# Routed experts by sorted token tiles in a four-layer, one-core kernel

## The chip, the cores and the metric

One core of a Trainium2 chip runs the whole program. The metric is the device time of one execution in microseconds, the median of several runs. Everything is float32 (some selections are float32r).

## What is computed

Eight sequences of 256 tokens, 128 features each, pass eight steps, each followed by a residual add and a layer norm:

```
x = LN(x + linear attention)              # l0
x = LN(x + MoE, top 1 of 8 experts)       # l1: relu(x w1[e] + b1[e]) w2[e] + b2[e], hidden 512
x = LN(x + attention, 16 heads, rope)     # l2
x = LN(x + two local-attention layers)    # l3
x = LN(x + Taylor linear attention)       # l4
x = LN(x + ternary feed-forward)          # l5
x = LN(x + cumulative cosine attention)   # l6
x = LN(x + shared expert + top 2 of 8)    # l7: silu(x Wg) * (x Wu) Wd, hidden 256
```

In l1 a token uses one expert, in l7 the shared one and two of eight, weighted by the sigmoids of their logits. The reference computes every expert on every token and masks the results.

## The kernel before, in words

The sequences go through in four turns (TURNS) of two streams, s = 0 and 1. PLAN (line 225) lists the stages of a turn, and `weave` (230) writes each engine's program out by merging the two streams' steps in the order of their planned times. The order on each engine is fixed, and engines meet through semaphores.

The token tile of a stream is `x[s]`, two halves of 128 tokens. A stage begins with `transpose_x` (525) into PSUM and a copy by ScalarE to `xT[s]` (`keep_xT`, 1163); it ends with the statistics (`spreads`, 1517), the power -0.5 on GpSimd (`rsqrt`, 2123) and `normed` (1528).

**l1** (`pe_l1`, 566): logits and route; then for each of the eight experts four up-products of 128 x 128 weights by 256 tokens, relu half on ScalarE (1174) and half on VectorE (`l1_relu`), eight down-products of 128 tokens, and a masked add on VectorE (`l1_add`, 1606). **l7** (`l7`, 954) does the same for nine experts with two hidden blocks, gate and up side by side: four up-products of 256 tokens, silu on ScalarE (1369), product on VectorE (`l7_gate`, 1930), four down-products, weighted add (1940). `l7_route` (from 1910) finds the two largest of eight by a sigmoid (1361), a maximum and its index.

The weights of l1 and l5 share `region_a`, those of l3 and l7 share `region_b`. SyncE's queue (470 to 507) loads each again in each turn when both streams have left the stage before, one large DMA each, and stores a sequence and loads the next one at the end of a turn.

**l2** matters to the change through GpSimd: `l2_prepare` (2127) clears `at_v` and adds a bias; VectorE's `l2_vals` (1654) writes into `at_v` after it, and PE's head selection waits for that. GpSimd takes its work in a fixed order too (`pool_l0` to `pool_l7`).

VectorE's program starts with eight products that build `xpos` (1507), after which `x_ready` is raised (1513), for which PE's first transpose waits.

Of the kernel before, what the change touches and what calls it, by code (L numbers as in the profile page):

```python
# [26 lines left out]
D = 128  # L27
# [23 lines left out]
def columns(parts):  # L51
# [9 lines left out]
    ("l1_gate", E0), ("l1_gb", E0), ("l1_eb", E0), ("l1_b1", E0 * 4), ("l1_b2", D),  # L61
    ("l3_scale", 2 * 4 * 64),
# [25 lines left out]

def shape_constants():
# [38 lines left out]
    put("xpos", x)  # L128
# [5 lines left out]
    put("ones", np.ones((128, 256)))  # L134
    put("rows8", (p[:, None] == (p // 32 * 32 + DH1)[None, :]))
    put("rows16", (p[:, None] == (p // 32 * 32 + DH2)[None, :]))
# [13 lines left out]
    return c, cr  # L150
# [5 lines left out]
    "pe_input": ("l0_qkv", "l1_lg", "l2_ct", "l3_qkv", "l4_p", "l6_qk", "l7_lg"),  # L156
    "pe_second": ("l0_kv", "l1_mTp", "l2_kp", "l3_tp", "l4_hs", "l5_yd", "l6_dn"),
    "pe_hidden": ("l1_z", "l3_z", "l5_z", "l7_z"),
# [8 lines left out]
    "pe_output": ("l0_out", "l1_y", "l2_y", "l3_y", "l4_y", "l6_yd", "l7_y"),  # L167
    "act_moved": ("l0_v_in", "l1_mT", "l2_cts", "l3_vin", "l4_oin", "l6_csd"),
    "act_stack": ("st_in", "l3_te", "l4_stin", "l5_sg", "l6_va"),
    "act_hidden": ("l1_ha", "l3_gld", "l5_h1", "l7_sg"),  # L170
    "act_probs": ("l2_p", "l3_e", "l4_sq", "l5_h2"),
    "act_out": ("l2_ob", "l3_ot", "l6_ot", "l7_pr"),
    "act_squares": ("l3_sqd",),
    "act_normedT": ("l3_hnTd",),
    "dve_first": ("l0_qk", "l1_mask", "l2_split", "l3_ss", "l4_ss", "l6_pr", "l7_lgb"),
    "dve_second": ("l0_kvs_in", "l1_hd", "l2_vs", "l3_qnd", "l4_xnd", "l5_h0", "l6_qkd", "l7_h"),
    "dve_sums": ("l1_acc", "l3_on", "l4_hsd", "l7_acc"),
# [18 lines left out]
class Track:  # L196

    def __init__(self, new, name, before=0):  # L200
        self.before = before
        self.sems = [new(f"{name}_{s}") for s in range(STREAMS)]
        self.total = 0


class Signal:


    def __init__(self, track, per_turn=1):
        self.track, self.offset, self.per_turn = track, track.total, per_turn  # L210
        track.total += per_turn
# [4 lines left out]
    def at(self, turn, k=0):  # L216

        return turn * self.track.total + (self.track.before + self.offset + k + 1)
# [3 lines left out]
X_OF = [-1, 0, 1, 2, 6, 7, 8, 9, 10]  # L222

L1_END, L2_HEADS, L2_END, L3_HEADS, L6_HEADS, L7_END = 31.5, 13, 38, 16, 11, 27
PLAN = (("l0", 0, 12), ("l1", 1, 35), ("l2", 2, 50), ("l3a", 3, 50, 0), ("l3f", 4, 15, 0), ("l3a", 3, 50, 1), ("l3f", 4, 15, 1),
        ("l4", 5, 34), ("l5", 6, 27), ("l6", 7, 52), ("l7", 8, 30))
# [3 lines left out]
def weave(turn, stages):  # L230

    def stream(s):
        begin = LAG * s
        for turn[s] in range(TURNS):
            for _, which, length, *layer in PLAN:
# [4 lines left out]
    going = [stream(s) for s in range(STREAMS)]  # L242
# [10 lines left out]
def build(nc, x_in, small_in, l1_in, l3_in, l5_in, l7_in, const_in, constr_in, out):  # L253
    with ExitStack() as ctx:
# [8 lines left out]
        def signal(name, per_turn=1, before=0):  # L263
# [3 lines left out]
            return Signal(tracks[at], per_turn)  # L267
# [6 lines left out]
        region_a = sb("region_a", [128, N_REGION_A])  # L274
        region_b = sb("region_b", [128, N_REGION_B])
# [19 lines left out]
        x = [sb(f"x{s}", [128, 2, D]) for s in S2]  # L295
# [38 lines left out]
        ex_h = [view(s, 0, 2, 4, 256) for s in S2]  # L334
# [48 lines left out]
        s_small, s_const, s_stage, s_zero, s_zd = (sem(n) for n in ("s_small", "s_const", "s_stage", "s_zero", "s_zd"))  # L383
        s_constr, s_xpos = sem("s_constr"), sem("s_xpos")
        s_wa, s_wb = sem("s_wa"), sem("s_wb")
        x_in_done, out_done = signal("x_in", 16), signal("out_done", 16)
        settled = {}
        chain = {e: sem(f"{e}_link") for e in ("act", "dve", "pool")}
        n_x = X_OF[-1] + 1
        n_ln = 10  # L390
        var_ready, rstd_ready = signal("var_ready", n_ln), signal("rstd_ready", n_ln)
        x_ready = signal("x_ready", n_x, before=1)
        xTp, xT_ready = signal("xTp", n_x), signal("xT_ready", n_x)

# [3 lines left out]
        l1_lg, l1_mask, l1_mTp, l1_mT = (signal(n) for n in ("l1_lg", "l1_mask", "l1_mTp", "l1_mT"))  # L398
        l1_z, l1_ha, l1_hd = signal("l1_z", 16), signal("l1_ha", 8), signal("l1_hd", 8)
        l1_y, l1_acc = signal("l1_y", 9), signal("l1_acc", 9)  # L400
# [29 lines left out]
        l7_lg, l7_lgb, l7_pr = (signal(n) for n in ("l7_lg", "l7_lgb", "l7_pr"))  # L430
        l7_z, l7_sg, l7_h = signal("l7_z", 18), signal("l7_sg", 18), signal("l7_h", 18)
        l7_y, l7_acc = signal("l7_y", 9), signal("l7_acc", 9)
# [38 lines left out]
        def _(sp):  # L471
# [3 lines left out]
            sp.dma_start(region_b[:, 0:N_CONSTR], constr_in).then_inc(s_stage, 16)  # L475

            def load_x(turn, s):
                sp.dma_start(x[s][:, :, :], x_in[2 * turn + s, :, :].rearrange("(t p) d -> p t d", p=128)).then_inc(x_in_done[s], 16)
# [3 lines left out]
            sp.dma_start(region_a[:, 0:N_L1W], l1_in).then_inc(s_wa, 16)  # L482
            sp.dma_start(small[:, N_FIRST:], small_in[:, N_FIRST:]).then_inc(s_small, 16)
            sp.wait_ge(s_constr, 1)
            for c in range(TURNS):
                for s in S2:
                    sp.wait_ge(x_ready[s], x_ready.at(c, -1))
                sp.dma_start(region_b[:, 0:2 * N_L3W], l3_in).then_inc(s_wb, 16)
                for s in S2:
                    sp.wait_ge(x_ready[s], x_ready.at(c, X_OF[2]))  # L490
                sp.dma_start(region_a[:, 0:N_L5W], l5_in).then_inc(s_wa, 16)
                for s in S2:
                    sp.wait_ge(x_ready[s], x_ready.at(c, X_OF[4]))
                sp.dma_start(region_b[:, 0:N_L7W], l7_in).then_inc(s_wb, 16)
                if c + 1 < TURNS:
                    for s in S2:
                        sp.wait_ge(x_ready[s], x_ready.at(c, X_OF[6]))
                    sp.dma_start(region_a[:, 0:N_L1W], l1_in).then_inc(s_wa, 16)
                for s in S2:
                    sp.wait_ge(x_ready[s], x_ready.at(c, n_x - 1))  # L500
                    sp.dma_start(out[2 * c + s, :, :].rearrange("(t p) d -> p t d", p=128), x[s][:, :, :]
                                 ).then_inc(out_done[s], 16)
                    if c + 1 < TURNS:
                        sp.wait_ge(out_done[s], out_done.at(c, 15))
                        load_x(c + 1, s)
            for s in S2:
                sp.wait_ge(out_done[s], out_done.at(TURNS - 1, 15))


        n_wa = 32  # L510
        n_wb = 32
# [3 lines left out]
        def _(pe):  # L515
# [3 lines left out]
            pe.wait_ge(s_zd, 1)  # L519
# [5 lines left out]
            def transpose_x(s, k, src=x, ready=None):  # L525
# [3 lines left out]
                if k == 0:  # L529
                    pe.wait_ge(x_in_done[s], x_in_done.at(turn[s], 15))  # L530
                    pe.wait_ge(x_ready[s], x_ready.at(turn[s], -1))
                else:
                    pe.wait_ge(x_ready[s], x_ready.at(turn[s], k - 1))
                for t in range(2):
                    ins = pe.transpose(P[s][0][:, 128 * t:128 * t + 128], src[s][:, t, :], ident)  # L535
# [5 lines left out]
            def l0_project(s):  # L541
                ins = mm(P[s][1][:, 0:256], W("l0_w", 0, 128), xT[s][:, :])
# [18 lines left out]
            def l1_logits(s):  # L561
                for t in range(2):
                    ins = mm(P[s][3][:, 8 * t:8 * t + 8], xT[s][:, 128 * t:128 * t + 128], W("l1_gate"))
                ins.then_inc(l1_lg[s], 1)

            def pe_l1(s):
# [1777 lines left out]
```

## Time and profile before

| what | value |
|---|---|
| median of 3 runs | 2146.6 us (2145.1 to 2147.09) |
| the profiled execution | 2146.59 us, its span 2144.8 us |
| busy, share of span | PE 81%, PE weight load 67%, VectorE 52%, ScalarE 44%, GpSimd 14% |
| mean granted TensorE clock | 0.876 of full |
| DMA | 65.15 MB, mean 30 GB/s |

The span is the profiled execution's from first to last instruction. The clock is a share of TensorE's full 2.4 GHz. Lines of the profile carry the line number in the kernel, the engine, the operation, output and input names and sizes, and a count ("x8").

### The profile page before, as it was taken

Reading aid. Unit: us, or ns where it says so; the run is one execution under the profiler, and the core shown is the slowest. Engines: PE = TensorE matmul, PEld = TensorE weight load, DVE = VectorE, ACT = ScalarE, POOL = GpSimd, SP = SyncE. Lnnn points to the kernel's source line nnn. Section 1 sums busy time; section 2 is a strip of 40 time slices with the busy share of each in tenths; the row PEclk is TensorE's granted clock in tenths of the full one; section 3 lists DMA queues with packets and bytes.
Section 4 is the critical chain, followed back from the end, with each engine's and each line's share of the span. In section 5 each row is a group of like instructions: output and inputs, shape, how many; then the busy total and the mean of one; then the engine's idle time right before and its main releaser. Section 6 shows DMA issues by size and latency. Waiting matters only on the chain.

```text
span 2144.8 us, 31155 instructions
## 1 busy us (share of the span) xinstructions
PE 1739.7 (81%) x11536; PEld 1437.3 (67%) x11536; DVE 1121.4 (52%) x3260; ACT 934.8 (44%) x2592; POOL 302.0 (14%) x295
## 2 busy tenths in 40 slices
PE   5986977989798697797978968778897896877888
PEld 5864756768686475575867746657686774665768
DVE  4466573155446657325545565732554557663255
ACT  1263564353216456435322545642532255564353
POOL 0004041000000413100000041310000004221000
PEclk9997988989798898798979889879897988987989
DMA  6100001010110000101011000010101100001000
GB/s 252 52 4 1 1 1 67 1 79 1 70 55 1 1 1 1 67 1 79 1 70 55 1 1 1 1 67 1 79 1 70 55 1 1 1 1 67 1 1 6
DMA packets 7382, 65.15 MB, mean 30 GB/s; under 512 B 576, under 2 KB 4672, under 8 KB 4800
## 3 DMA queue, kind: packets, MB, share of 16 engines
q1 hardware_dynamic: 7232, 63.17, 7.5%
q8 instruction: 92, 1.51, 0.3%
q14 instruction: 58, 0.48, 0.1%
HBM read 62.12 MB, written 1.05 MB: 29 GB/s over the span
## 4 chain that ended last, share of the span: by engine, by line
PE 67%; DVE 21%; ACT 6%; issue 3%; POOL 1%; DMA 1%; DVEq 0%; SPq 0%; POOLq 0%; ACTq 0%
PE P L523 62%; DVE scr L453 3%; DVE tiny L1667 2%; PE P L761 2%; ACT scr L1309 1%; DVE stats L1520 1%; DVE x L1532 1%; DVE scr L1732 1%; POOL rstd L2125 1%; PE P L743 1%; PE P L535 1%; ACT opr L1208 1%; DVE scr L1739 1%; DVE scr L1717 1%; DVE tiny L1698 1%
## 5 line engine op out<-in xcount | busy, mean ns | idle before, releaser
L2125 POOL TENSOR_TENSOR rstd<-ve,const 128x2 f32<-128x2 f32 x80 | 56.8, 709 | 1427.5 <-DVE ve L1526 1417.9
L523 PE MATMUL P<-scr 128*32 128x256 f32 (+4 forms) x2112 | 217.8, 347 | 16.6 <-ACT scr L1309 8.2
L523 PE MATMUL P<-opr 128*128 128x256 f32 (+1 forms) x896 | 188.8, 327 | 42.6 <-ACT opr L1215 29.7
L523 PEld LDWEIGHTS P<-opr 128*128 128x128 f32 x896 | 154.1, 222 | 70.0 <-issue 56.7
L523 PEld LDWEIGHTS P<-scr 128*128 128x128 f32 (+2 forms) x2112 | 162.2, 156 | 55.0 <-issue 13.1
L523 PE MATMUL P<-xT,region_a 128*128 128x256 f32 x640 | 162.7, 405 | 0.0
L535 PE MATMUL P<-const,x 128*128 128x128 f32 x160 | 41.1, 348 | 126.9 <-DVE x L1532 79.8
L1749 DVE CUSTOM_DVE_ANT_0 scr<-P,const,tiny 128x128 f32<-128x128 f32 (+1 forms) x256 | 96.4, 415 | 85.4 <-PE P L523 84.7
L523 PEld LDWEIGHTS P<-region_a,scr 128*128 128x128 f32 x1152 | 138.7, 192 | 3.3
L523 PE MATMUL P<-xT,region_b 128*128 128x256 f32 x576 | 140.6, 400 | 0.0
L523 PE MATMUL P<-region_a,scr 128*128 128x128 f32 x1152 | 139.6, 275 | 0.0
L523 PEld LDWEIGHTS P<-xT,region_a 128*128 128x128 f32 x640 | 126.0, 205 | 16.8
L1271 ACT ACTIVATE scr<-scr,tiny 128x128 f32<-128x128 f32 (+1 forms) x256 | 114.3, 448 | 52.4 <-DVE tiny L1749 50.5
L523 PE MATMUL P<-region_b,shT 128*128 128x512 f32 x192 | 104.5, 689 | 32.2 <-DVE scr L1717 23.1
L523 PE MATMUL P<-opr,constr 128*128 128x256 f32 x512 | 108.4, 305 | 21.3 <-DVE scr L1658 20.7
L523 PE MATMUL P<-scr,qTm 128*128 128x128 f32 (+1 forms) x512 | 117.8, 364 | 8.4 <-ACT scr L1263 8.4
L523 PEld LDWEIGHTS P<-region_b,scr 128*128 128x128 f32 (+1 forms) x1024 | 121.8, 191 | 3.6 <-issue 0.9
L523 PE MATMUL P<-region_b,scr 128*128 128x128 f32 (+1 forms) x1024 | 123.9, 276 | 0.2
L523 PEld LDWEIGHTS P<-xT,region_b 128*128 128x128 f32 x576 | 113.3, 202 | 15.1
L2139 POOL TENSOR_TENSOR tiny<-tiny,const 128x8 f32<-128x8 f32 (+1 forms) x48 | 107.9, 2258 | 89.2 <-DVE tiny L1704 89.2
L1181 ACT ACTIVATE scr<-P,small 128x256 f32<-128x256 f32 x128 | 53.8, 471 | 149.1 <-PE P L523 148.5
L535 PEld LDWEIGHTS P<-const,x 128*128 128x128 f32 x160 | 19.2, 162 | 143.4 <-DVE x L1532 79.1
(196 smaller groups left out, 3370.7 us busy)
## 6 DMA issues: line engine op xcount, KB each, us to landing
region_a<-in_l SPq DMA_DIRECT2D x4, 4096.0 KB, 12.2
region_b<-in_l SPq DMA_DIRECT2D x4, 3456.0 KB, 11.0
region_b<-in_l SPq DMA_DIRECT2D x4, 3114.0 KB, 11.1
region_a<-in_l SPq DMA_DIRECT2D x4, 2816.0 KB, 9.8
small<-in_small SPq DMA_DIRECT2D x1, 2588.0 KB, 23.7
const<-in_const SPq DMA_DIRECT2D x1, 1304.5 KB, 6.6
region_b<-in_constr SPq DMA_DIRECT2D x1, 1280.0 KB, 9.3
x<-in_x SPq DMA_DIRECT2D x8, 128.0 KB, 2.2
```

The lines of the kernel that those rows point to most:

```text
L453: ins = engine.tensor_tensor(b[:, :, k, :], q[:, :, 1 - k, :], sin, ALU.mult)
L523: return pe.matmul(out_, lhsT, rhs, start=start, stop=stop)
L535: ins = pe.transpose(P[s][0][:, 128 * t:128 * t + 128], src[s][:, t, :], ident)
L743: ins = pe.transpose(P[s][3][:, 256 * k + 128 * t:256 * k + 128 * t + 128], l3_tok[s][:, k, t, 128 * p:128 * p + 128], ident)
L761: ins = pe.transpose(P[s][h % 2][:, 128 * b:128 * b + 128], l3_sm[s][:, h % 2, 128 * b:128 * b + 128], ident)
L1181: ins = nc.scalar.activation(ex_h[s][:, e % 2, f, :], P[s][2 * e % 3][:, 256 * f:256 * f + 256], ACT.Relu, bias=W("l1_b1", 4 * e + f, 4 * ...
L1208: nc.scalar.mul(qmask[s][i], f32(qst[s]), C(name, i, i + 1)).then_inc(done[s], 1)
L1271: ins = nc.scalar.activation(b, b, ACT.Exp, scale=-1.0, bias=tiny[s][:, a + t:a + t + 1], accum_out=tiny[s][:, 128 + 8 * t + h:129 + 8 * t ...
L1667: v.tensor_reduce(m_tok[s][:, :, j], P[s][0][:, :].rearrange("p (t k) -> p t k", t=2), X, ALU.max).then_inc(l2_su[s], 1)
L1749: ins = v.tensor_tensor_reduce(l3_sm[s][:, h % 2, lo:hi], P[s][h % 2][:, lo:hi], C("band", lo, hi), inverses(s, t, 0)[:, h:h + 1], 3.0e38, ...
L2125: g.tensor_tensor(rstd[s][:, :], ve[s][:, :], C("mhalf", 0, 2), ALU.pow).then_inc(rstd_ready[s], 1)
L2139: g.tensor_tensor(tiny[s][:, 32 + a:32 + b], tiny[s][:, a:b], C("mhalf", 0, b - a), ALU.pow).then_inc(l3_rn[s], 1)
```

## The change

The program is cut in three parts, each over all four turns. `x` becomes eight tiles that stay in SBUF (all loaded at the start). Part 1 is l0 and the routing of l1 (`r1`). Part 2 is l2 to l6 and the routing of l7 (`r7`). Part 3 is the shared expert (`s7`), whose output is kept in `acc`. The routed experts run between part 1 and part 2 (jobs 0 and 1) and after part 3 (jobs 2 and 3):

```
+JOBS = ((1, (0,)), (1, (1, 2, 3)), (7, (0, 1, 2)), (7, (3,)))
+CHOICES = {1: 1, 7: 2}
+GROUPS = [CHOICES[m] * 4 * len(turns) for m, turns in JOBS]
+TILES = [n + 7 for n in GROUPS]
+RING1, RING7 = 4, 4
```

So GROUPS is 4, 12, 24, 8 blocks of 128 rows and TILES 11, 19, 31, 15. A sort gives each chosen row a place, so that each expert's rows start at a multiple of 128. Seven spare tiles cover the padding, and all of them are computed always. In order for job n:

- PE `ranks(n)`: two products with a triangle and with ones over the masks (8 columns a group). VectorE `sort(n)`: some 20 small operations on 8 to 248 columns, giving `place` (a row's place) and `expert` (a tile's expert). It stands after the routing of the last turn of the job, so `sort(0)` and `sort(2)` stand before the next turn.
- GpSimd `scatter(n)`: one indirect DMA for each group, 128 rows of 512 B from `x` to `sorted_in[n]` in HBM (cleared at the start by 11 DMAs). SyncE `load_sorted(n)` brings it into SBUF.
- For each tile: SyncE reads the expert's number into a register and loads that expert's weights; PE, ScalarE and VectorE compute; SyncE stores the tile to `sorted_out[n]`.
- GpSimd `collect(n)`: one indirect DMA for each group back; VectorE `gather(n)`: sum (job 0, 1: with x; job 2, 3: with `acc`, two shares) and statistics; GpSimd `job_norm(n)`; VectorE `gathered(n)`: the norm.

SyncE's queue:

```
+            def load_expert(n, i):
+                moe, g = JOBS[n][0], FIRST_TILE[n] + i
+                slots = len(ring[moe])
...
+                if use >= slots:
+                    sp.wait_ge(s_y_in if moe == 1 else s_y, g - slots + 1)
+                e = sp.value_load(expert[0:1, g:g + 1], min_val=0, max_val=7)
+                if moe == 1:
+                    sp.dma_start(ring[1][use % slots], l1_in[bass.ds(e, 1), :, :].rearrange("o p f -> p (o f)")
...
+            def two_jobs(a, ahead, at):
...
+                for k, (n, i) in enumerate(tiles):
+                    store(n, i)
+                    if k + ahead < len(tiles):
+                        load_expert(*tiles[k + ahead])
+                    if k == at:
+                        load_sorted(a + 1)
```

A load is 128 rows of 1156 numbers (578 KB; l1, its biases with it) or of 768 (384 KB; l7). A store is 64 KB. PE's loop over the tiles of a job, where `up` is four products of 128 x 128 by 128 tokens and `down` four (l1) or two (l7):

```
+                for i in range(T + 1):
+                    if i < T:
+                        up(i)
+                        if i % 4 == 1 and i + 3 < T:
+                            turned(i // 4 + 1)
+                    if i:
+                        down(i - 1)
...
+            stages = (pe_l0, pe_r1, pe_l2, pe_l3a, pe_l3f, pe_l4, pe_l5, pe_l6, pe_r7, pe_s7)
+            weave(turn, stages, 0)
...
+            job(0)
+            job(1)
+            pe.wait_ge(s_y_in, FIRST_TILE[2])
+            weave(turn, stages, 1)
+            weave(turn, stages, 2)
...
+            job(2)
+            job(3)
```

In `job`, `up(i)` waits until tile i - 2's hidden values are made; `turned` transposes four tiles of tokens. For l1 ScalarE makes two hidden blocks by relu and VectorE the other two and the output with its bias; for l7 ScalarE does one silu of 256 columns and the copy of the output, VectorE one product of 256 columns.

GpSimd and VectorE at the joins:

```
+            def pool_r7(s):
+                yield 5
+                if s == 1 and job_of(7, turn[s]) is not None:
+                    scatter(job_of(7, turn[s]))
...
+            weave(turn, stages, 0)
+            collect(0)
+            job_norm(0)
+            weave(turn, stages, 1, (later(1, 5),))
+            weave(turn, stages, 2)
+            collect(2)
+            job_norm(2)
+            collect(3)
+            job_norm(3)
```

VectorE does `gather(0)` inside job 1, `gather(1)` inside l2 of turn 0 of part 2, and after job 3 `gather(2)`, `gathered(2)`, `gather(3)`, `gathered(3)`. The weights of l3, l5 and the shared expert are each loaded once. `xpos` is built from a staging load of 1792 KB that also holds the float32r selections (1280 KB before).

## Rows read from the trace of the kernel before

**Rows 1.** The page: busy time by engine, and the chain that ended last by engine
```profile
PE 1739.7 (81%) x11536; PEld 1437.3 (67%) x11536; DVE 1121.4 (52%) x3260; ACT 934.8 (44%) x2592; POOL 302.0 (14%) x295
...
PE 67%; DVE 21%; ACT 6%; issue 3%; POOL 1%; DMA 1%; DVEq 0%; SPq 0%; POOLq 0%; ACTq 0%
```

**Rows 2.** Busy time by stretch, turn 1: l0, l1, l2-l6, l7, turn change
```profile
core 0: us, PE busy (x) PEld busy (x) DVE busy (x) ACT busy (x) POOL busy (x), PEclk, DMA share, GB/s
...
549.00:567.00 18.00, 10.28 (x36) 7.46 (x36) 8.08 (x30) 4.25 (x10) 1.42 (x2) 0.59 0.48 184
567.00:631.00 64.00, 60.87 (x407) 56.71 (x406) 29.50 (x106) 14.53 (x35) 1.37 (x2) 0.97 0.00 1
631.00:1020.00 389.00, 310.70 (x2144) 247.60 (x2144) 209.29 (x562) 193.91 (x558) 69.89 (x65) 0.86 0.07 28
1020.00:1077.00 57.00, 52.57 (x300) 47.57 (x300) 31.40 (x114) 21.10 (x45) 1.82 (x4) 0.93 0.00 1
1077.00:1084.00 7.00, 1.53 (x5) 1.10 (x6) 0.48 (x2) 0.49 (x2) 0.10 (x1) 0.50 0.47 132
```

**Rows 3.** Busy time by stretch: one expert of l1, one of l7, both streams
```profile
582.49:589.52 7.03, 7.03 (x50) 6.62 (x49) 2.88 (x8) 1.68 (x6) 0.00 (x0) 1.00 0.00 0
...
1043.17:1048.41 5.24, 5.24 (x34) 4.83 (x33) 3.41 (x11) 1.54 (x4) 0.00 (x0) 1.00 0.01 3
```

**Rows 4.** The DMAs: issues with size and median us to landing
```profile
region_a<-in_l SPq DMA_DIRECT2D x4, 4096.0 KB, 12.2
...
x<-in_x SPq DMA_DIRECT2D x8, 128.0 KB, 2.2
out<-x SPq DMA_DIRECT2D x8, 128.0 KB, 1.9
small<-in_small SPq DMA_DIRECT2D x1, 540.0 KB, 3.9
```

**Rows 5.** The DMAs, from 24 to 32 us: what the engines moved
```profile
DMA packets 162, 3.43 MB, mean 428 GB/s; under 512 B 16, under 2 KB 16, under 8 KB 16
```

**Rows 6.** The timeline: an issue by SyncE at the turn change
```profile
545.90 0.38 SPq L478 DMA_DIRECT2D x<-in_x  x1
```

**Rows 7.** The timeline, start of the kernel
```profile
10.96 2.42 POOL L2118 CAST constr<-region_b 128x2560 fp32r<-128x2560 f32 x1 [2.62 <-DMA region_b<-in_constr]
...
14.35 1.09 PE L535 MATMUL P<-const,x 128*128 128x128 f32 x4 [14.35 <-DVEq L1513]
```

**Rows 8.** Groups by line and form: busy us, mean ns of one
```profile
L1595 DVE TENSOR_SCALAR scr<-P,small 128x256 f32<-128x256 f32 x128 | 56.1, 479 | 107.6 <-PE P L523 107.4
...
L1930 DVE TENSOR_TENSOR scr<-P,scr 128x256 f32<-128x256 f32 x144 | 58.5, 422 | 62.7 <-ACT scr L1369 62.6
...
L1369 ACT ACTIVATE scr<-P 128x256 f32<-128x256 f32 x144 | 54.1, 385 | 109.3 <-PE P L523 102.7 <-DVE scr L1930 6.6
...
L1532 DVE TENSOR_SCALAR x<-res,mv,rstd 128x128 f32<-128x128 f32 x128 | 42.7, 403 | 9.3 <-POOL rstd L2125 9.3
...
L1606 DVE SCALAR_TENSOR_TENSOR res<-P,tiny,res 128x128 f32<-128x128 f32 x112 | 33.9, 344 | 20.6 <-PE P L523 20.6
...
L1704 DVE TENSOR_SCALAR tiny<-tiny 128x8 f32<-128x8 f32 x32 | 7.3, 228 | 1.1
...
L1871 DVE TENSOR_TENSOR_SCAN scr<-const,scr 128x256 f32<-128x256 f32 x8 | 5.5, 692 | 29.0 <-ACT scr L1345 29.0
```

**Rows 9.** The timeline, routing of l7: table load, maximum, last mask
```profile
1035.36 1.28 ACT L1361 ACT_TABLE_LOAD   x1
...
1036.11 0.23 DVE L1910 MAX8 tiny<-tiny 128x8 f32<-128x8 f32 x2
...
1037.90 0.17 DVE L1924 TENSOR_TENSOR tiny<-tiny 128x16 f32<-128x16 f32 x1
```

**Rows 10.** The timeline, start of l2: GpSimd's first step and VectorE's values
```profile
631.02 0.72 POOL L2130 TENSOR_TENSOR scr<-x,small 128x256 f32<-128x256 f32 x1
...
644.63 0.48 DVE L1658 TENSOR_TENSOR scr<-P,small 128x128 f32<-128x128 f32 x2
```

More of the change, by code:

```diff
@@ L489, in _ @@
[L489 to L507, printed above, removed]
@@ new lines, in pe_r1, with ranks @@
+                ins.then_inc(r1_lg[s], 1)
+                yield 5
+                if s == 1 and job_of(1, turn[s]) is not None:
+                    ranks(job_of(1, turn[s]))
+            def ranks(n):
+                m, turns = JOBS[n]
+                for s in S2:
+                    pe.wait_ge(routed[m][s], routed[m].at(turns[-1]))
+                c = GROUPS[n] * 8
+                for at, tri in ((0, C("tri", 0, 128)), (256, C("tri", 128, 256))):
+                    ins = mm(B[6][:, at:at + c].rearrange("p (k g e) -> p k g e", k=CHOICES[m], e=8), tri, choices(n))
+                ins.then_inc(s_ranks, 1)
@@ new lines, in gathered @@
+            def gathered(n):
+                m, turns = JOBS[n]
+                dve.wait_ge(s_rstd, n + 1)
+                done = x1 if m == 1 else x7
+                for i, (t, s) in enumerate((t, s) for t in turns for s in S2):
+                    for h in range(2):
+                        ins = v.tensor_scalar(x[2 * t + s][:, h, :], got[n][:, 2 * i + h, :], lnm[:, 2 * i + h, 0:1],
+                                              lnv[:, 12 + 2 * i + h:13 + 2 * i + h], ALU.subtract, ALU.mult)
+                    ins.then_inc(done[s], 1)
@@ L2096, in dve_l6, with dve_r7, dve_s7, later @@
                 yield L6_HEADS + 2 * H3 + 8
-                normed(s, 8)
-            def dve_l7(s):
-                yield from l7(s)
-                yield L7_END
-                spreads(s)
-                yield L7_END + 2
-                normed(s, 9)
-            weave(turn, (dve_l0, dve_l1, dve_l2, dve_l3a, dve_l3f, dve_l4, dve_l5, dve_l6, dve_l7))
+                normed(s, 7)
+            def dve_r7(s):
+                yield 2
+                r7_choose(s)
+                yield 5
+                if s == 1 and job_of(7, turn[s]) is not None:
+                    sort(job_of(7, turn[s]))
+            def dve_s7(s):
+                for f in range(2):
+                    yield 3 + f
+                    s7_gate(s, f)
+                yield 6
+                s7_add(s)
+            def later(n, at):
+                for _ in gather(n):
+                    yield at
+                    at += 1.5
+                yield at + 3
+                gathered(n)
+            def both(n, last):
+                sums, half = gather(last), TILES[n] // 2
+                for i in job(n):
+                    if i >= half:
+                        next(sums, None)
+                    if i == half + 7:
+                        gathered(last)
+            stages = (dve_l0, dve_r1, dve_l2, dve_l3a, dve_l3f, dve_l4, dve_l5, dve_l6, dve_r7, dve_s7)
+            weave(turn, stages, 0)
+            for _ in job(0):
+                pass
+            both(1, 0)
+            weave(turn, stages, 1, (later(1, 20),))
+            weave(turn, stages, 2)
+            for _ in job(2):
+                pass
+            for _ in job(3):
+                pass
+            for _ in gather(2):
+                pass
+            gathered(2)
+            for _ in gather(3):
+                pass
+            gathered(3)
         @block.gpsimd
```

869 lines of the change are left out of this document (527 added, 342 removed).

## The prediction

> **What bounds the kernel now.** I read the page first: TensorE (PE) is busy for 81% of the span and carries 67% of the chain that ended last; VectorE carries 21% [rows 1]. That is an average over stages, so the second view is busy time by stretch for one turn [rows 2]: l0 takes 18 us, l1 64, l2 to l6 389, l7 57, the turn change 7. In l1 PE is busy for 60.87 of 64 us and in l7 for 52.57 of 57; both run at 0.93 or more of the full clock. These stages are bound by matmuls, and four turns of both are 4 x (64 + 57) = 484 us of 2144.8. In l2 to l6 PE is busy for 310.70 of 389 us at a clock of 0.86, with waits on the other engines between. The third view cuts out one expert for both streams [rows 3]: 7.03 us in l1, 5.24 in l7, PE never idle. In l1 that is 8 up-products of 256 tokens and 16 down-products of 128, so 32 units of 128x128 weights by 128 tokens, 0.22 us each; l7's 24 units give 0.218. DMA, lastly, is nearly free: weights come in large pieces while something else runs.
>
> **The change part by part.** The profiled execution took 2146.59 us, its span 2144.8, so 1.8 lie outside; it is the median of the runs shown (2146.6) to the first decimal. I add up the new span stage by stage.
>
> *Tiles.* The routed work falls from 16 groups x 8 units x 8 experts to 30 tiles x 8 units in l1, and in l7 to 46 tiles x 6 units plus a shared expert. PE alone would need 8 x 0.22 = 1.76 us a tile in l1 and 6 x 0.218 = 1.31 in l7, plus some 0.12 for transposes. But every tile now fetches its own weights through a ring of four, and SyncE's queue does it behind the store. Slot k frees when tile k's output has been copied, which is one `up`, one `down` and a copy after the start of `up(k+1)`: 0.88 + 0.88 + 0.45 = 2.2 us in l1 (copy and wake bounded by [rows 8], 0.344 and 0.385, plus about 0.1). Then SyncE issues the store, 0.38 [rows 6], reads the expert's number (no row shows such a read: nothing at the low end, the 2.2 us of a small load from HBM [rows 4] at the high end; I take 0.7, as it moves four bytes and not 128 KB) and issues the load, which lands 3.9 us after its issue for 540 KB [rows 4], so 4.0 for 578 KB and, at 428 GB/s [rows 5], 3.5 for 384. With 0.1 for the wake that is L = 5.2 us in l1 and 4.7 in l7. Those weights are wanted three tiles after `up(k+1)`, so three periods last 2.2 + 5.2 = 7.4: **2.5 us a tile in l1**. In l7 (0.88 + 0.44 + some 0.6) + 4.7 = 6.6 gives 2.2; I take **2.3**, since a PE with gaps has run at 0.86 [rows 2]. Jobs 0 and 1 then last 30 x 2.5 + 6 for filling and draining two jobs = 81; jobs 2 and 3 46 x 2.3 + 5 = 111. The bytes are no bound: 642 KB a tile in l1 take 1.5 us at that rate.
>
> *Start and part 1.* `xpos` now waits for a staging load of 1792 KB for 1280, 1.2 us at 428 GB/s behind the landing at 10.96 [rows 7]; PE began at 14.35 [rows 7], now 15.5. The seven other loads of `x`, the clearing and the rest of the weights lie under part 1. l0 with routing: 18 us a turn [rows 2] (the wait for the second `x`, 2.2, goes, the routing's transpose, copy and logits come), 72. `sort(0)` is some 21 operations between 0.228 and 0.692 each [rows 8], mostly short: 6 us on VectorE in front of turn 1. GpSimd's `scatter(0)` stands before turn 1's `l0_ones`: 4 indirect DMAs. **An indirect DMA** is in no row. Low end 0.4 of GpSimd's time (SyncE's issue, [rows 6]), high end 2.2 (each waits out a small load, [rows 4]); they are of this size and queued without waiting, so I take the middle, 1.3. Turn 1 loses 6 + 3 = 9 in all. After turn 3: routes 4.6 (two streams of 2.0 [rows 9] and their bias), `ranks` 0.5, `sort(1)` 6: 11. Part 1 ends at 15.5 + 72 + 9 + 11 = 107.5, the jobs at 188.5. `scatter(1)`, 12 x 1.3, and its load are covered by job 0's 28 us; `gather(0)` by job 1.
>
> *Part 2.* 4 x 389 = 1556 stays [rows 2]. Each turn gets `r7` without an expert stage around it: transpose, copy and logits 1.6, bias 0.2, table load and sigmoid 1.5 and 2.0 from maximum to mask [rows 9], and the second stream's sigmoid, behind which ScalarE holds l2's copy of `xT`: 6 a turn, 24. `gather(1)` and `gathered(1)` put 6 x 1.5 + 12 x 0.4 [rows 8] = 13.8 us on VectorE inside l2 of turn 0, which is half busy there: 6. The dearest place is **turn 3**: GpSimd writes out 24 indirect DMAs of `scatter(2)` before `l2_prepare`. `at_v` is cleared first thing in l2 [rows 10] and wanted 13.6 us later. Now the sort (7) is done some 16 us after l6's end, the scatter at 16 + 31 = 47, `l2_prepare` at 49, where about 21 would do: 28, and 5 more for VectorE behind the sort, 33. Part 2: 1556 + 24 + 6 + 33 = 1619, to 1807.5.
>
> *Part 3 and the jobs.* Rest of the last route 2, ranks and `sort(3)` 7, shared expert 24 units x 0.218 = 5.2 a turn for both streams and a handoff, 6.5 x 4 = 26: 35, to 1842.5. Jobs 2 and 3: 1953.5. `collect(2)`, 24 x 1.3 + 2.2 = 33, fits under job 3 (15 x 2.3 = 34.5), barely.
>
> *Tail.* VectorE alone does `gather(2)`: 6 steps of four products-and-sums at 0.344 and four small ones at 0.228 [rows 8], 2.3 each: 14. GpSimd's `collect(3)` stands behind `job_norm(2)`: 0.7 + 8 x 1.3 + 2.2 = 13.3. Then `gather(3)` 4.6, the norm 2, stores 3. Tail 37: span 1990.5, **time 1992 us**, 7% less.
>
> *A rule weighed.* The row of 428 GB/s [rows 5] is for three loads queued at once. The Trainium skill, DMA: Bandwidth & Descriptors, section Bandwidth, advises at least 1 MiB a DMA for 75% of the peak and lists 0.95 us for 64 KB and 6.15 for 1 MB. It speaks against this change. An estimate by its table, interpolated, is 3.8 us for a load of l1, 2.7 for one of l7, 0.95 for a store; if they did not overlap, 4.8 and 3.6 a tile, and 2121 in all. The sum here goes by the landings [rows 4]. The trace agrees with it only in part: the Trainium skill has 341 GB/s for 1 MB, and the queued loads moved 428.
>
> **The rivals.**
> (a) *PE-bound tiles.* The read is nearly free or landings shorter when nothing else moves, and the ring keeps ahead: 1.9 and 1.5 us a tile, 30 x 0.6 + 46 x 0.8 = 55 less, of which 9 come back as `collect(2)` outlasts a job 3 of 22 us. **1946**. For it: at the rate of [rows 5] the bytes need only 1.5 us a tile.
> (b) *Dearer queues.* Indirect DMAs at the high end, 2.2: scatter(2) +22, scatter(0) +4, collect(2) out from under job 3 +19, collect(3) +7: 2044; with the register read at 2.2 as well, half a microsecond more on 76 tiles, 2082.
> (c) *The slow clock.* Gaps between tiles let PE's clock fall to its lower level, as it does where PE is busy for half the time (0.59 in l0 [rows 2], against 1.00 with PE full [rows 3]). Then 8 and 6 units of 0.44 with transposes bind, 3.75 and 2.87 a tile: +37 +26, **2055**.
> (d) *Slower than before: GpSimd's queue.* One mechanism: an indirect DMA of 128 rows holds GpSimd for the time p. It is exposed in turn 3's l2 (24), in the two last collections (24 less cover, and 8), in turn 1 (4) and, above 1.6, in front of job 1 (12): some 72 us for each microsecond of p. The gain of 154 is gone at p = 3.6; at p = 4 the time is 2180. Against it: it is nearly twice the dearest small DMA shown.
> (e) *Loads one after another*, if the queue took up a load only after the last transfer's landing: a tile costs 4.0 + 1.9 (l1) and 3.5 + 1.9 (l7) [rows 4], 3.4 and 3.1 more: 2237. Against it: 428 GB/s with loads queued [rows 5]. This would be the Trainium skill's batching rule (DMA: Bandwidth & Descriptors, Bandwidth) at its worst.
> That the change doesn't do what it says can't be here: the 76 tiles are computed whatever the routing.
>
> **How the numbers follow.** Forecast 0.44; (a) 0.22; (b) 0.19; (c) 0.07; (d) 0.05; (e) 0.03. The range reaches from a little below (a) to the far end of (b) and holds (c): 1935 to 2080. Faster by over 0.2% (about what a measurement of this kernel can tell) is everything but (d) and (e): 0.92; 0.01 for within 0.2%, 0.07 for slower.
>
> **What would show each step.** In the profile after: tile periods of 2.5 and 2.3 us with PE's weight loads waiting for the DMA of the ring (right) or for activations ((a)); the granted clock in the job stretches; in the last l2, VectorE's values waiting for GpSimd's memset for some 28 us; GpSimd's spacing of indirect DMAs, 1.3; part 2 of 389 us a turn plus 6; a tail of 37 us after the last `down`. Wrong would be a kept stage that is not 389 us, or a ring read that costs several microseconds.

## The result, and the profile after

The changed kernel takes 2018.19 us (2016.48 to 2022.16), the kernel before beside it 2146.22: ratio 0.9406 (95% 0.939 to 0.9423), 128 us or 6% faster. The forecast was 1992, 26 us too low, inside its range. A second measurement of the same kernel gave 2023.43 (2014.97 to 2029.33), ratio 0.9424: it spreads more than the kernel before, and the edits below are read against the mean of both ratios, 0.9415.

The page of the changed kernel, busy time by engine, queues, and the chain that ended last by engine; it answers to [rows 1]:

```profile
PE 1490.2 (74%) x10068; PEld 1203.7 (60%) x10068; DVE 1007.9 (50%) x2968; ACT 871.9 (43%) x2493; POOL 390.0 (19%) x379
...
DMA packets 45354, 73.00 MB, mean 36 GB/s; under 512 B 4576, under 2 KB 31584, under 8 KB 44704
...
PE 52%; DVE 22%; ACT 7%; issue 7%; POOL 5%; DMA 5%; SPq 2%; DVEq 0%; POOLq 0%
```

TensorE's busy time fell by 250 us, but only 128 came off the clock. The chain says where the rest went: DMA, GpSimd, the engines' own issue and SyncE's queue, together 5% of the chain before, are 19% now. The mean rate of the DMAs says nothing: 36 GB/s over the span are mostly the start and two stretches of over 200.

Busy time by stretch, against [rows 2]: part 1; jobs 0 and 1; turns 0 to 3 of part 2; the last route, sort and shared expert; jobs 2 and 3; tail.

```profile
core 0: us, PE busy (x) PEld busy (x) DVE busy (x) ACT busy (x) POOL busy (x), PEclk, DMA share, GB/s
16.00:105.00 89.00, 54.09 (x195) 43.49 (x196) 52.87 (x263) 14.44 (x44) 10.60 (x18) 0.66 0.49 167
105.00:192.00 87.00, 63.93 (x498) 59.83 (x498) 30.19 (x106) 21.72 (x67) 16.77 (x18) 0.95 0.74 226
192.00:602.00 410.00, 310.96 (x2146) 247.40 (x2146) 218.80 (x605) 194.52 (x559) 85.27 (x79) 0.85 0.03 10
602.00:1001.00 399.00, 316.67 (x2156) 251.44 (x2156) 212.47 (x590) 197.45 (x564) 69.99 (x64) 0.85 0.00 1
1001.00:1396.00 395.00, 314.96 (x2156) 250.37 (x2156) 211.48 (x590) 196.96 (x564) 68.94 (x63) 0.85 0.00 1
1396.00:1826.00 430.00, 318.78 (x2160) 253.58 (x2160) 218.12 (x609) 197.97 (x565) 93.41 (x88) 0.82 0.04 13
1826.00:1866.00 40.00, 31.55 (x162) 26.17 (x162) 17.31 (x72) 12.57 (x31) 7.77 (x8) 0.83 0.04 14
1866.00:1975.00 109.00, 77.45 (x590) 70.22 (x590) 19.40 (x46) 35.01 (x103) 22.71 (x24) 0.98 0.69 203
1975.00:2016.00 41.00, 0.68 (x4) 0.52 (x4) 20.45 (x83) 0.27 (x1) 11.16 (x10) 0.56 0.15 42
```

Set against the ledger of the prediction: part 1 ends at 105 (107.5 forecast), jobs 0 and 1 take 87 (81). A turn is cut where GpSimd prepares the next l2, some 4 us before the routing is through; so cut, the forecast (389, 6 for each routing, 6 for the gather in turn 0, 33 for the scatter in turn 3) was 397 for turn 0, 395 for turn 1, 821 for turns 2 and 3 together and 41 for part 3 with the last routing. They took 410, 399, 825 and 40. Jobs 2 and 3 took 110 to the last product at 1975.9 (111), the tail 41 (37). Half of the error is turn 0.

The cut at 105 us hides two errors of opposite sign. The ledger has TensorE wait for `sort(1)` (6 us) before job 0, but job 0 doesn't need it: TensorE transposed the first tiles at 100.8 us, while VectorE's sort ended at 105.1. From 100.8 on, jobs 0 and 1 took 91 us, 10 more than forecast.

*The tiles.* SyncE's queue in job 0:

```profile
144.06 0.32 SPq L597 DMA_DIRECT2D sorted_out<-scr  x1
145.15 0.34 SPq L584 DMA_DIRECT2D region<-in_l  x1
...
155.22 0.32 SPq L597 DMA_DIRECT2D sorted_out<-scr  x1
156.30 0.34 SPq L584 DMA_DIRECT2D region<-in_l  x1
```

Between the two stores lie four tiles and 11.16 us, 2.8 us a tile. Store end to load start is 145.15 - 144.38 = 0.77: the register read lies there (0.7 taken; a run below takes it out). The issues with their landings, and what the engines moved from 150 to 180 us, show the term that was off:

```profile
region<-in_l SPq DMA_DIRECT2D x47, 384.0 KB, 3.9
region<-in_l SPq DMA_DIRECT2D x30, 578.0 KB, 5.0
sorted_out<-scr SPq DMA_DIRECT2D x76, 64.0 KB, 3.2
```

```profile
DMA packets 3216, 7.32 MB, mean 244 GB/s; under 512 B 384, under 2 KB 1792, under 8 KB 3213
```

An l1 load lands after 5.0 us (the median of all thirty), not 4.0; an l7 load after 3.9, not 3.5.

*Turn 0.* VectorE, then TensorE, at the start of part 2 (the bracket is the idle time before, and what ended it):

```profile
210.37 0.94 POOL L2459 DMA_INDIRECT region<-sorted_out,place  x1 [0.30 <-issue]
212.91 0.42 DVE L1846 TENSOR_TENSOR region<-region,x 128x256 f32<-128x256 f32 x1 [21.08 <-DMA region<-sorted_out,place]
218.59 0.76 DVE L1896 TENSOR_TENSOR opr<-scr,opr 128x256 fp32r<-128x256 f32 x2
...
219.86 1.35 PEld L640 LDWEIGHTS P<-opr,constr 128*128 128x128 f32 x6 [20.01 <-DVE opr L1896]
```

VectorE's first act in turn 0 is to wait 21 us for `collect(1)`, the last of whose twelve indirect DMAs is issued at 210.37; l2's own work stands behind, and TensorE stands still for 20. The prediction had `gather(1)` inside l2, "which is half busy there".

*Turn 3.* The waits from 1396 to 1450 us (who waited <- for what: total, times, longest), and GpSimd's queue there:

```profile
POOL sorted_in L2449 <- DVE expert L1801: 16.4, 1, 16.4
...
DVE scr L1909 <- POOL scr L2395: 27.5, 1, 27.5
```

```profile
1412.08 1.08 POOL L2449 DMA_INDIRECT sorted_in<-x,place  x1 [16.39 <-DVE expert L1801]
1413.46 0.97 POOL L2449 DMA_INDIRECT sorted_in<-x,place  x1 [0.30 <-issue]
...
1441.26 0.96 POOL L2449 DMA_INDIRECT sorted_in<-x,place  x1 [0.30 <-issue]
...
1444.03 0.15 POOL L2395 MEMSET scr<- 128x32 f32 x1 [0.15 <-POOL scr L2393]
```

The 24 indirect DMAs stand between the sort and the memset that l2 wants: VectorE waits 27.5 us (28 forecast), TensorE behind it 31.6, and the DMAs come every 1.26 us (1.3).

### The profile page after: what moved, and what is told of

It reads as the page before. It is cut to its first block, busy times and chain, and to the rows that moved or that the text cites. A ratio compares the mean times of both kernels' runs of the same rounds, so it can differ in the third digit from the quotient of the medians.

```text
span 2016.7 us, 28287 instructions
## 1 busy us (share of the span) xinstructions
PE 1490.2 (74%) x10068; PEld 1203.7 (60%) x10068; DVE 1007.9 (50%) x2968; ACT 871.9 (43%) x2493; POOL 390.0 (19%) x379
## 4 chain that ended last, share of the span: by engine, by line
PE 52%; DVE 22%; ACT 7%; issue 7%; POOL 5%; DMA 5%; SPq 2%; DVEq 0%; POOLq 0%
PE P L640 47%; DMA region<-in_l 3%; DVE scr L531 3%; DVE tiny L1918 3%; PE P L895 2%; POOL region L2459 2%; ACT scr L1473 1%; POOL sorted_in L2449 1%; DVE scr L1983 1%; PE P L877 1%; ACT opr L1372 1%; POOL rstd L2384 1%; DVE scr L1990 1%; PE P L652 1%; DVE scr L1968 1%
## 5 line engine op out<-in xcount | busy, mean ns | idle before, releaser
L640 PE MATMUL P<-scr,region 128*128 128x128 f32 (+2 forms) x1312 | 259.7, 354 | 55.5 <-DMA region<-in_l 33.3
L640 PEld LDWEIGHTS P<-scr,region 128*128 128x128 f32 (+1 forms) x1312 | 218.3, 201 | 94.1 <-DMA region<-in_l 41.1
L640 PE MATMUL P<-scr 128*128 128x64 f32 (+4 forms) x2112 | 219.2, 348 | 18.5 <-ACT scr L1473 8.2
L640 PE MATMUL P<-opr,constr 128*128 128x256 f32 x512 | 110.9, 312 | 66.4 <-DVE scr L1909 65.7
L640 PE MATMUL P<-region,scr 128*128 128x128 f32 (+1 forms) x1064 | 137.2, 277 | 2.7 <-DVE scr L2176 1.6
L640 PEld LDWEIGHTS P<-region,scr 128*128 128x128 f32 (+1 forms) x1064 | 129.0, 193 | 5.6 <-DVE scr L2176 3.2
L640 PEld LDWEIGHTS P<-opr,constr 128*128 128x128 f32 x512 | 90.8, 218 | 68.6 <-DVE opr L1896 35.4
L640 PE MATMUL P<-region,shT 128*128 128x512 f32 x192 | 106.5, 697 | 33.9 <-DVE scr L1968 24.8
L877 PE MATMUL P<-const,scr 128*128 128x128 f32 x256 | 44.8, 312 | 87.3 <-DVE scr L1990 87.3
L1918 DVE TENSOR_REDUCE tiny<-P 128x2 f32<-128x512 f32 x128 | 87.5, 692 | 41.2 <-PE P L640 39.8
L640 PEld LDWEIGHTS P<-region,shT 128*128 128x128 f32 x192 | 38.2, 214 | 94.9 <-DVE scr L1968 41.6
```

What stands on the lines that cost most here:

```text
L640: return pe.matmul(out_, lhsT, rhs, start=start, stop=stop)
L877: ins = pe.transpose(P[s][3][:, 256 * k + 128 * t:256 * k + 128 * t + 128], l3_tok[s][:, k, t, 128 * p:128 * p + 128], ident)
L1918: v.tensor_reduce(m_tok[s][:, :, j], P[s][0][:, :].rearrange("p (t k) -> p t k", t=2), X, ALU.max).then_inc(l2_su[s], 1)
```

## The experiments

Ten runs were made: the changed kernel again, eight kernels with one edit each, and one with five edits together. "Fewer" and "less" are against the mean ratio of 0.9415 unless said otherwise.

### The losses, one at a time

**The changed kernel again.**

> The changed kernel unchanged, as the measure for the three beside it: 2018 us, ratio to the kernel before 0.94.

2023.43, ratio 0.9424 (0.9393 to 0.9455). Between the two profiled executions turns 1 and 2 of part 2 agree to 0.1 us (399.3 and 399.4, 442.6 and 442.7, from one preparation of l2 to the next). The stages that wait for DMAs don't: jobs 0 and 1 took 84.2 and 89.0 us from the first store to the last, jobs 2 and 3 took 106.5 and 109.4 from the first store to the last product, turn 0 408.7 and 411.7. So a gain inside part 2 can be read to a few tenths, one in the jobs only to some 3 to 5 us.

**The gather behind l2's first steps.** VectorE takes up `gather(1)` only after the place given to it in the weave.

```
             def later(n, at):
+                yield at
                 for _ in gather(n):
```

> VectorE's first step of the summing of job 1 is put 20 units into l2 of turn 0 instead of in front of it. Theory: VectorE's 21.1 us wait for the collection stands on the path of that turn, so turn 0 of part 2 falls from 410 us to some 394 and the time by 15 us, to 2003. Rival (the turn is long because VectorE has 14 us more to do): 410 stays and the time moves by less than 3 us.

2004.51, ratio 0.934 (0.9324 to 0.9356): 0.0075 less, 16 us. Turn 0, from one preparation of l2 to the next, took 392.6 us where it had been 408.7. TensorE's waits from 188 to 235 us are short ones now; the 20 are gone:

```profile
PE P L640 <- DVE scr L1909: 4.1, 2, 2.2
PE P L797 <- DVE tiny L1918: 3.1, 2, 2.7
```

So the loss in turn 0 is where the first step is written, not the work of the gather.

**l2's preparation ahead of the scatter in turn 3.**

```
                 l2_prepare(s)
+                if s == 1 and turn[s] and job_of(7, turn[s] - 1) is not None:
+                    yield 1
+                    scatter(job_of(7, turn[s] - 1))
                 yield L2_END + 9
...
-                if s == 1 and job_of(7, turn[s]) is not None:
+                if s == 1 and turn[s] == TURNS - 1:
                     scatter(job_of(7, turn[s]))
```

> GpSimd prepares l2 of the last turn for both streams before it writes the 24 indirect DMAs of job 2. Theory: VectorE's 27.5 us wait for that preparation is wholly on the path; the last turn falls from 430 us to some 403 and the time by 27, to 1991. Rival (the path then waits for the next GpSimd step or VectorE's sort): less than 10 us.

1986.79, ratio 0.9261 (0.9245 to 0.9276): 0.0154, 33 us, and this alone passes the forecast. GpSimd's queue:

```profile
1396.37 0.15 POOL L2395 MEMSET scr<- 128x32 f32 x1 [0.15 <-POOL scr L2393]
1410.21 1.08 POOL L2449 DMA_INDIRECT sorted_in<-x,place  x1 [13.69 <-DVE expert L1801]
```

The same 24 DMAs at the same spacing stand behind l2's memset and cost nothing that shows: the loss was the order in one queue, not the DMAs. The sort stands where it stood on VectorE, and yet all 33 us came back; the 27 expected was VectorE's wait alone.

**The load ahead of the store** in SyncE's loop over the tiles.

```
-                    store(n, i)
                     if k + ahead < len(tiles):
                         load_expert(*tiles[k + ahead])
+                    store(n, i)
```

> SyncE issues a tile's weight load before the store of the tile's output instead of after it. Theory (the ring's latency sets the period, a third of it for each period): 0.32 us of issue less in l1 and 0.32 plus the wait for the output copy in l7, so periods of 2.65 and 2.15 in place of 2.8 and 2.4, 3 + 9 = 12 us less, 2006. Rival (PE or its helpers bind, or the transfers' bytes): no change within 3 us.

2015.76, ratio 0.9402 (0.9387 to 0.9418): 3 us below the mean of the changed kernel's two and no different from the first, while 12 were expected. By the total the rival has it, but the trace shows the theory at work and the gain spent elsewhere. Jobs 2 and 3 took 100.0 us from the first store to the last product, 6.5 less than in the changed kernel's first profile and 9.4 less than in its second (9 expected). The tail took 45.9 us where it had been 40.8 and 40.4: `gather(2)` now waits 5.0 us for `collect(2)`, which the longer job 3 had hidden (a wait of 0.15). Jobs 0 and 1 took 82.6 us from first to last store (84.2 and 89.0; 3 less expected), with landings of 5.1 us.

**No register read.** `e` is `i % 8`, and the two loads below (not shown) take their rows at that fixed place; the output isn't the reference's.

```
-                e = sp.value_load(expert[0:1, g:g + 1], min_val=0, max_val=7)
+                e = i % 8
```

> The expert of a tile is taken from the tile's number modulo 8, not from the sorted table, so SyncE reads no register; the output is not the reference's. Theory: 0.77 us between store and load become some 0.1, the ring's loop is shorter by 0.65 and the period by a third of that, 0.22: 76 x 0.22 = 17 us less, 2001. Rival (the read is hidden): no change.

2010.02, ratio 0.9362 (0.9347 to 0.9378): 0.0053, 11 us of the 17 expected. SyncE's queue:

```profile
144.01 0.32 SPq L597 DMA_DIRECT2D sorted_out<-scr  x1
144.37 0.43 SPq L584 DMA_DIRECT2D region<-in_l  x1
```

Store to load is 0.04 now instead of 0.77 (the read is real), but the load's own issue takes 0.43 for 0.34, and the loads land after 4.1 and 5.1 us for 3.9 and 5.0. Jobs 2 and 3 took 98.7 us, 7.8 less than in the first profile (10 expected), and the tail 43.1, 2.3 more, for `gather(2)` waits 2.3 us for `collect(2)`.

### What the tiles wait for

**No reloads.** The weights of the first four tiles of each pair of jobs serve all.

```
                 if use >= slots:
-                    sp.wait_ge(s_y_in if moe == 1 else s_y, g - slots + 1)
+                    return
...
-                    pe.wait_ge(s_expert[m][(g - first) % slots], 16 * ((g - first) // slots + 1))
+                    pe.wait_ge(s_expert[m][(g - first) % slots], 16)
```

> Only the first four tiles of each routed stage load weights; the others use them again, so the output is not the reference's. Theory: tiles fall to what PE and its helpers need, 1.9 to 2.0 us in l1 and 1.5 to 1.6 in l7 against 2.8 and 2.4: 30 x 0.85 + 46 x 0.85 = 64 us less, of which some 8 come back in the collection of job 2, which outlasts a shorter job 3: 1962. Rival (PE, ScalarE or VectorE bind already): less than 15 us.

1963.36, ratio 0.9148 (0.9132 to 0.9163): 0.0267, 57 us (1962 was expected). That is what loading the experts' weights tile by tile, the register reads with it, costs in the time; the tiles themselves shrank by more. Jobs 2 and 3 from the first store on:

```profile
1845.00:1910.00 65.00, 63.25 (x561) 62.49 (x559) 18.69 (x44) 33.27 (x98) 16.17 (x18) 1.00 0.29 77
```

66 us to the last product for 46 tiles where it was 107, TensorE full. The tail grew from 41 to 51, since `collect(2)` no longer fits under job 3: `gather(2)` waits 10.7 us for it.

**Eight slots in l1, six in l7.** The four and two more slots lie in the regions of the weights that a pair of jobs doesn't use; l3's weights are loaded behind job 1 for that.

```
-RING1, RING7 = 4, 4
+RING1, RING7 = 8, 6
...
             two_jobs(0, RING1, 4)
+            sp.dma_start(l3_weights, l3_in).then_inc(s_w3, 16)
```

> Eight weight slots in l1 and six in l7 for four, with the same loads. Theory (latency, not bytes): seven tiles cover a loop of 8.5 us, five tiles one of 7, so both periods fall to the floor of the run without reloads, and job 1 waits some 5 us for its sorted rows: 1970. Rival (bytes: 642 and 448 KB a tile at the 309 GB/s that the engines give when they are full): periods of 2.1 and 1.5, 21 + 41 - 13 = 49 us less, 1969; if the small packets cost more when the queue is full, 2.4 and 2.0, 1988.

1982.6, ratio 0.9237 (0.9221 to 0.9252): 0.0178, 38 us. What the engines moved from 140 to 160 us, and the landings:

```profile
DMA packets 3110, 6.98 MB, mean 349 GB/s; under 512 B 396, under 2 KB 1749, under 8 KB 3107
```

```profile
region<-in_l SPq DMA_DIRECT2D x47, 384.0 KB, 4.0
region<-in_l SPq DMA_DIRECT2D x30, 578.0 KB, 6.0
```

With more loads in flight the engines move 349 GB/s instead of 244, and each l1 load lands later: a landing is not a constant of its size. The medians of all thirty, 6.0 for 5.0, include the first loads, which are issued together (eight here, four before); within the two stretches they are 5.4 and 4.8. TensorE is busy throughout from 140 to 160 us; with eight slots l1 is bound by matmuls again (63.6 us from first to last store in jobs 0 and 1, 62.5 without reloads). Jobs 2 and 3 take 82.9 us and not 106.5, which is not the 65.7 of the run without reloads, and the tail is 51.4: so the time missed the 1970 expected by 13 us. The rival's last case, 1988, is nearer, but it is l7's tiles that stayed above the floor (82.9 / 45 = 1.84 us), and l1's didn't.

**Half of each load.** Only the first half of each row is brought, 289 and 192 KB.

```
-                    sp.dma_start(ring[1][use % slots], l1_in[bass.ds(e, 1), :, :]...
+                    half = N_L1W // 2 if use >= slots else N_L1W
+                    sp.dma_start(ring[1][use % slots][:, 0:half], l1_in[bass.ds(e, 1), :, 0:half]...
```

> The changed kernel, in which every tile's weight load but the first four of each pair of jobs brings only the first half of each of its 128 rows (289 KB in l1, 192 KB in l7); what lies in the other half of the slot is a previous tile's, so the output isn't the reference's. The landing was the mis-sized term of the tile's period: (2.2 + 0.38 + 0.77 + landing + 0.1) / 3 gives 2.8 us with a landing of 5.0. Theory (bytes set the landing: 128 KB landed in 2.2 us, 384 in 3.9, 578 in 5.0): 3.2 and 2.6 us, so periods of 2.2 in l1 and under 2 in l7, that is 18 and 20 us less, of which collect(2) takes some 4 back: ratio 0.925, 1984 us. Rival (the count of rows or packets and the queue's own work set it, not bytes): the landings stay over 4.3 and 3.4 us, periods 2.6 and 2.2, 2008 us or more, ratio over 0.935.

2000.75, ratio 0.9331 (0.9316 to 0.9347): 0.0084, 18 us of some 35 expected.

```profile
region<-in_l SPq DMA_DIRECT2D x42, 192.0 KB, 2.5
region<-in_l SPq DMA_DIRECT2D x26, 289.0 KB, 3.1
```

The landings are as bytes would have it (2.6 and 3.2 expected, on a line through 128, 384 and 578 KB), so the rival, rows or packets, falls. But against the changed kernel's first profile jobs 0 and 1 came out 11 us shorter where 18 were expected, jobs 2 and 3 12 for 20; the tail grew by 4.3, as expected. One stretch shows a reason. SyncE's queue at the passage from job 2 to job 3:

```profile
1892.26 0.43 SPq L594 DMA_DIRECT2D scr<-sorted_in  x1
1892.74 1.09 SPq L599 DMA_DIRECT2D sorted_out<-scr  x1
1894.62 0.34 SPq L589 DMA_DIRECT2D region<-in_l  x1
1895.01 0.43 SPq L599 DMA_DIRECT2D sorted_out<-scr  x1
1896.22 0.34 SPq L589 DMA_DIRECT2D region<-in_l  x1
...
1897.81 0.34 SPq L589 DMA_DIRECT2D region<-in_l  x1
```

After the load of job 3's sorted tokens SyncE has fallen behind, and then it does a tile every 1.6 us (0.43 + 0.77 + 0.34 and gaps), more than the 1.34 from tile to tile that TensorE shows in l7 without reloads; at 1899.94, when the load issued at 1897.81 had landed, TensorE had waited 3.9 us. SyncE's 1.6 us a tile is a floor of its own under the period.

### The routing in front of l2, and all edits together

**ScalarE's copy for l2 ahead of the routing's sigmoid**, except in the turn before a sort.

```
                 keep_xT(s, 2)
+                if turn[s] and job_of(7, turn[s] - 1) is None:
+                    yield 0.5
+                    r7_sigmoid(s, turn[s] - 1)
...
```

(In `act_r7` the sigmoid then stands only in the turns with a sort.)

> In turns 0, 1 and 3 (all but the one before a sort inside part 2; the last has no l2 behind it) ScalarE copies l2's tokens before it makes the sigmoid of the routing. Theory: l2 stood 5 us behind that sigmoid; turns 1 and 2 of part 2 shorten by 3 to 4 us each, 2011. Rival (VectorE's choice of experts stands in front of l2 just as long): no change.

2010.01, ratio 0.9364 (0.9348 to 0.938): 0.0051, 11 us. ScalarE at the start of turn 2, first in the changed kernel, then in this one:

```profile
1006.05 0.21 ACT L1644 ACTIVATE tiny<-tiny 128x16 f32<-128x16 f32 x1 [1.96 <-DVE tiny L2153]
1006.17 0.63 ACT L1301 COPY xT<-P 128x256 f32<-128x256 f32 x2
```

```profile
997.81 0.74 ACT L1301 COPY xT<-P 128x256 f32<-128x256 f32 x2 [1.71 <-PE P L652]
998.57 1.28 ACT L1644 ACT_TABLE_LOAD   x1
```

Turn 1, from preparation to preparation, took 395.9 us where it had been 399.3, the stretch to the preparation of turn 3 439.2 for 442.6. That is 7 of the 11, and shown; the other 4 are no more than what the two measurements of the changed kernel differ by.

**All five edits in one kernel.**

> Five edits in one kernel: the first step of every gather left behind a turn's l2, l2's preparation ahead of the scatter in the last turn, the load ahead of the store in the jobs, eight and six weight slots in place of four, and ScalarE's copy for l2 ahead of the routing's sigmoid. Theory (five losses that lie at different places of the span and don't share a cover): their ratios to the kernel before add up. Against the changed kernel's 0.941 (mean of its two) they gave -0.007, -0.015, -0.001, -0.018 and -0.005, in all -0.046: ratio 0.895, 1921 us, turns 0 to 3 near 393, 395, 395 and 395 us. Rival (the load and the ring share one cover, and the shorter jobs leave routing and collect(2) bare): the ring's gain covers that of the load, and with the shorter jobs the sorting of job 1 and collect(2) end later than the tiles; then 0.905 or more, 1943 us. By it the first row of the last turn's scatter, which now stands behind the memsets, would also be late for job 2, and the first store of part 3 come over 45 us behind the end of turn 3's l6.

1927.78 (1927.58 to 1932.49), ratio 0.8991 (0.8976 to 0.9006): faster than the kernel before by 218 us and than the changed kernel by 91. The five alone gave 16 + 33 + 3 + 38 + 11 = 101, so a tenth of it overlaps, between the theory (0.895) and the rival (0.905). Turns 0 to 2 took 395.4, 392.6 and 392.5 us. The rival's mark, a last scatter that delays job 2, is absent: the first store came 43.8 us after the second stream's transposes for the routing, 43.0 in the changed kernel. Its other half is there. VectorE's first step of `gather(2)`:

```profile
1884.30 0.61 DVE L1864 SCALAR_TENSOR_TENSOR region<-region,share,scr 128x128 f32<-128x128 f32 x2 [14.92 <-DMA region<-sorted_out,place]
```

In the changed kernel that step had waited 0.15 us. With jobs 2 and 3 done in 77 us, `collect(2)` outlasts job 3, and the tail is 55.6 for 40.8. About 10 of these 15 are already in the ring's own figure; the other 4 and the load's gain, which the ring covers, are most of the missing tenth.

Jobs 2 and 3 still take 77 us. SyncE's queue there:

```profile
1856.35 0.43 SPq L597 DMA_DIRECT2D sorted_out<-scr  x1
1857.55 0.35 SPq L587 DMA_DIRECT2D region<-in_l  x1
1857.94 0.43 SPq L597 DMA_DIRECT2D sorted_out<-scr  x1
1859.14 0.35 SPq L587 DMA_DIRECT2D region<-in_l  x1
```

It does a tile every 1.59 us, and in the 77 us it waits only 12 for the other engines. 45 such periods are 72 us, while TensorE needed 65.7 for the same tiles without reloads. So SyncE's issues and reads are near the pace of l7 now. They need not be the only limit: 17 times, 12.7 us in all, ScalarE's output copy waits for an earlier store to land. No run separates the two.

## Why the prediction was right, and where it was off

- **The bound and the sign.** Right: l1 and l7 were bound by matmuls, and 250 us of TensorE's work fell away. What came back shows in the chain as 14 points more of DMA, GpSimd, issue and SyncE's queue.
- **Tiles of l7.** Period 2.3 forecast; from the first store to the last product 106.5 us, over 45 periods 2.37. The number was right partly by luck. The step's own sum gave 2.2, and the 0.1 on top was for a TensorE with gaps at a clock of 0.86; the granted clock was 0.98. What filled the 0.1 was the landing, 3.9 for 3.5, and the read, 0.77 for 0.7: (1.92 + 0.38 + 0.77 + 3.9 + 0.1) / 3 is 2.36.
- **Tiles of l1.** The mis-sized term is "so 4.0 for 578 KB": 5.0 us. Put into the step's own sum, (2.2 + 0.38 + 0.77 + 5.0 + 0.1) / 3 is 2.8, the measured period, for 2.5; 30 x 2.8 + 6 is 90, and from 100.8 us on the jobs took 91. That the time from 105 us is only 6 over the forecast comes from `sort(1)`, charged in front of the jobs and in fact beside them. The 3.9 us came from a single load of 540 KB, the 428 GB/s from large ones. In the ring, loads, stores and sorted tokens share the engines.
- **How the period answers to its terms.** The formula gave the level, but an edit to a term moved the time by less: 11 us for 17 (read gone), 3 for 12 (load first), 18 for 35 (half the bytes). Three givers-back are seen. The tail returned 2.3, 5.1 and 4.3 us (only half the bytes had some 4 of it in the expectation), because `collect(2)`, forecast to fit under job 3 "barely", fitted under no shorter one. Landings grow when more loads are in flight (5.4 us with eight slots for 4.8), and SyncE has its floor of 1.6 us a tile. Whether they explain all of it stays open.
- **Turn 0.** The failed step is "`gather(1)` and `gathered(1)` ... inside l2 of turn 0, which is half busy there: 6". It charged the work and not the wait: the generator starts at the turn's beginning, so a wait for a collection just begun stood in front of l2. The turn took 13 more than forecast; the run that moved the wait gained 16 and left 392.6 us, so of the 6 charged for the work some 2 at most are there.
- **Turn 3.** The mechanism and the sum were right, 33 forecast and 33 gained by the order, but not the split. The 5 us "for VectorE behind the sort" are not there: with the scatter moved and the sort left, turn 3 takes 399.1 us from the first step of its preparation to the routing's transposes, as long as turn 1 of the changed kernel (399.1), which has no sort in front. The whole 33 came from the place of the scatter; 31.6 of it are seen as one wait of TensorE.
- **Indirect DMAs.** 1.26 us for 1.3, register read 0.77 for 0.7: rival (b), dearer queues, and rival (d), slower from 3.6 us on, are out.
- **The routing.** 6 us a turn were about right for turn 2 (396 by the run with the early preparation, for 389, so 7); turn 1 had 10. The run with the copy moved shows 3 to 4 us of it in ScalarE's order.
- **The tail.** 41 for 37: `collect(3)` 13.3 was 14.0, as the power on 128x12 in front took 2.31 us and not 0.7; `gather(3)` to the norm 5.7 for 4.6, the norm 1.1 for 2; and 7 us from the norm's end to the span's for 3.
- **Rivals (a), (c), (e).** PE-bound tiles did not come (the weight loads waited 41 us for the ring's DMAs, at 40 places in the four jobs), though 1963 without reloads shows what they would give, 17 us above (a)'s 1946, the loss in turn 0 among them. The granted clock was 0.95 and 0.98 in the jobs: (c) is out. So is (e), loads one after another, which wanted 5.9 us a tile in l1. By the estimate from the table of the Trainium skill, DMA: Bandwidth & Descriptors, section Bandwidth, with DMAs that don't overlap, 2121 would have come; 2018 did. The Trainium skill's advice there of at least 1 MiB a DMA agrees with the low rate here (244 GB/s with four slots of 578 KB), but the runs put the remedy in the number of loads in flight: 349 GB/s with the same 578 KB.

In sum, by the cuts of the table: part 1 -2, jobs 0 and 1 +6, turn 0 +13, turn 1 +4, turns 2 and 3 +4, part 3 -1, jobs 2 and 3 -1, tail +4: 27, rounding included, for the 26 us by which the span missed.

## What to carry to other kernels

Ask of every step put into an in-order queue what stands behind it and how long it waits, not how much it does: two orders cost 16 and 33 us here, and the same work in the same queue, behind the urgent step, cost nothing. Size a ring of buffers by its round trip (slot free, issue, landing) divided by the time of a tile, with the landing as it is under that load; four slots were too few for l1, eight were enough. Then count the issuing queue's own time for a tile: 1.6 us of SyncE is more than l7's tile wants. When a stage shrinks, look at what it hid, before you call an edit useless: `collect(2)` was free under 107 us of jobs, cost 5 under 100 and 15 under 77.

## What the hardware showed that was not expected

- 128-row loads of 578 KB land after 5.0 us with four slots and 6.0 with eight (medians of all; 4.8 and 5.4 in the stretches where the engines move 244 and 349 GB/s); loads of half the bytes land after 3.1.
- A store of 64 KB lands after 3.2 us among these loads, longer than a store of 128 KB in the kernel before (1.9).
- An indirect DMA of 128 rows of 512 B holds GpSimd for 0.96 us and comes every 1.26, from the second to the last of 24 in a row; it hardly depends on the direction (0.94 for the rows brought back).
- A register read from SBUF with a load at a dynamic address costs SyncE 0.77 us between two DMAs, 0.04 without it; the load's issue then takes 0.43 us for 0.34.
- The store behind the load of job 1's sorted tokens held SyncE's queue for 3.09 us (at 123.50 in the changed kernel) where others take 0.32 to 0.43; the period's sum has no such term.
